# Feed-forward block of a four-layer graph network: full FP32 products replaced by products of rounded upper and lower parts, in a new order of work

## Chip, cores and metric

The kernel runs on one core of a Trainium2 chip. The metric is the device time of one execution in microseconds (us), lower is better.

## What is computed

The input is x, 32 graphs of 256 nodes with 256 features, and one adjacency matrix of 256 x 256 that all graphs share. Four layers follow each other, each closed by a residual sum and a layer normalisation without weights:

```python
x = layernorm(x + L0(x, adj))   # graph attention, 4 heads, then a second one with one head, then feed-forward
x = layernorm(x + L1(x, adj))   # messages: deg * (x Wi + b) + adj (x Wj)
x = layernorm(x + L2(x, adj))   # masked attention, 8 heads of 32
x = layernorm(x + L3(x, adj))   # messages, as L1
```

The change is in the end of L0, where `out` (256 x 256 for each graph) comes from the second graph attention:

```python
out = elu(gat_heads(h, adj, W_out, a_out))
ffn = maximum(out @ w1 + b1, 0.0) @ w2 + b2
y = ffn + out
return (y - mean(y)) / sqrt(var(y) + eps) * ln_gamma + ln_beta
```

## The kernel before

**Batches and stages.** A batch is one graph, and 32 of them go through the same steps. Everything of a batch lies in SBUF as tiles of 128 partitions x 2 x 256. The steps of a batch are spread over four to five turns of one software pipeline: `on(i, shift, step)` in the function `iteration` of each engine runs a step in turn i for batch i - shift. One turn of the steady state therefore holds one whole batch's worth of work, from five different batches. Each engine has its own list of steps, written out in a fixed order (from line 429 on POOL, 696 on ACT, 1083 on DVE, 1434 on PE, and `load_xt`, `load_x`, `store` on SP); engines meet by semaphores only, and within an engine nothing overtakes.

**Banks.** PSUM has 8 banks, and the table `BANKS` (line 25) gives each bank the tiles that pass through it in one turn, in order, with their shifts. Two counting semaphores for each bank say how many tiles were filled and how many were read; `filled`, `was_read` and `vacant` work out the count to wait for. The set `IMPLIED` names waits that other waits cover, and these are left out. Every instruction carries one wait; further ones are instructions of their own on its engine.

**Two kinds of product.** Most products are made by `product3` (line 1194): each operand is held as an FP32R upper part and the FP32R rest, and three products (upper by upper, upper by lower, lower by upper) are accumulated. ScalarE (ACT) writes the upper part (`activation(..., Copy)` to an FP32R tile) and VectorE (DVE) or GpSimd (POOL) the rest by a subtraction (`lower` line 868, `heads_lower` line 407, `xt_lower` line 363). A few products are plain FP32: the attention times values (`attend_3`, line 1390), `project_o` (line 1403), and the feed-forward block.

**Feed-forward block before.** After the second attention (`attend_2`) its tile `av_` is turned into `out2_t` in place, features on partitions, by `elu_relu_2`, `elu_exp_2` (ACT, lines 625 and 629) and `elu_2` (DVE, line 937). `feed_forward_1` (line 1302) makes four FP32 products of 128 x 256 into `hid`. `hidden` (ACT, line 641) adds the bias, applies the ReLU and writes to `hid`, which is `p2`. `feed_forward_2` (line 1313) makes, for each of four 128 x 128 parts of `y`, two FP32 products with `w2_s` and one FP32 product of `out2_t` with the identity matrix, which turns `out` round and adds it as the residual:

```python
for k in range(K):
    nc.tensor.matmul(part, hid[:, k, rows_cut(t)], w2_s[:, k, rows_cut(c)],
                     start=(k == 0), stop=False)
ins = nc.tensor.matmul(part, out2_t[:, c, rows_cut(t)], ident[:], start=False, stop=True)
```

`feed_forward_sum` and `stats_0` (DVE) follow in the same turn, `norm_0` in the next.

**Transpositions** (`transposes`, line 1209) turn four 128 x 128 squares of FP32 by TensorE: `turn_1` (4 a batch), `turn_2`, `turn_3` (8), `turn_x1`, `turn_x2`, `turn_x3`; `coeff_rows_2` (line 1293) turns two narrow ones. `pairs_2` (line 1247) makes the two logit squares of the second attention by two products of 4 rows, one after the other, into the two halves of the bank tile `e2_`; `logits_2`, `leaky_2`, `exp_2`, `inverse_2`, `probs_2` and `turn_2` follow.

Of the kernel before, what the change touches and what calls it, by code (L numbers as in the profile page):

```python
# [33 lines left out]
)  # L34

DEPTH = 4
# [6 lines left out]
        "filled last f", "filled last wh00", "filled last wh01", "filled last wh10",  # L43
    )),
    mybir.EngineType.Pool: frozenset(),
    mybir.EngineType.Activation: frozenset((
        "filled last a", "filled last a3", "filled last av0", "filled last av1", "filled last av2",
        "filled last av3", "filled last av_", "filled last e2_", "filled last e3", "filled last f",
# [3 lines left out]
        "filled last wh11", "filled last y", "filled t3_4", "filled wh00",  # L52
# [3 lines left out]
        "filled last t1_2", "filled last t1_3", "filled last t2_", "filled last t3_5", "filled last t3_6",  # L56
        "filled last t3_7", "filled last x2t", "filled last xt", "filled last y", "filled s3", "filled s5",
        "filled s6", "filled s7", "filled t1_1", "filled t3_1", "read last m0", "read last m1", "read m0",
# [6 lines left out]
        "vacant e1", "vacant e2", "vacant e2_", "vacant e3", "vacant f", "vacant f2", "vacant hid", "vacant k",  # L65
        "vacant m3_0", "vacant q", "vacant s0", "vacant s1", "vacant s4", "vacant s5", "vacant t2_",
        "vacant t3_5", "vacant t3_6", "vacant v", "vacant w2_1", "vacant wh01", "vacant wh10", "vacant wh11",
        "vacant x2t", "vacant x3t", "vacant xt",
# [4 lines left out]
class Banks:  # L73
# [27 lines left out]
    def filled(self, tile, b, last=""):  # L101
        return self.full[self.place[tile][0]], self.count(tile, b), f"filled {last}{tile}"

    def was_read(self, tile, b, last=""):
        return self.read[self.place[tile][0]], self.count(tile, b), f"read {last}{tile}"
# [15 lines left out]
def build(nc, x, xt, adj, adjt, w_heads, w_heads_t, w_out, w_out_t, a_columns, w1, w2, l1_wt, wq_t, wk_t, wv_t, wo_t,  # L121
# [4 lines left out]
    PT3 = 6  # L126
# [7 lines left out]
    with ExitStack() as ctx:  # L134
# [11 lines left out]
        def sem(name):  # L146
# [8 lines left out]
        w1_s, w2_s, wo_s = sb("w1_s", [P, K, D]), sb("w2_s", [P, K, D]), sb("wo_s", [P, K, D])  # L155
# [28 lines left out]
        coeff2 = sb("coeff2", [P, T, 4])  # L184
        p2 = sb("p2", [P, T, N])
# [3 lines left out]
        out2_t = sb("out2_t", [P, K, N])  # L189
# [7 lines left out]
        pt2_h, pt2_l = mj1_h, mj1_l  # L197
        q_h, q_l = lower_sb("q_h", [P, K, N]), lower_sb("q_l", [P, K, N])
# [26 lines left out]
        banks.setup_bank = 0  # L225
# [9 lines left out]
        l1_hi, l1_lo, adj_ready, qkv_hi, qkv_lo, l3_hi, l3_lo = (  # L235
            sem(n) for n in ("l1_hi", "l1_lo", "adj_ready", "qkv_hi", "qkv_lo", "l3_hi", "l3_lo"))
# [11 lines left out]
                                                         sem("elu2_exp"))  # L248
        yn_ready, scaled_ready, res1_ready = sem("yn_ready"), sem("scaled_ready"), sem("res1_ready")
# [36 lines left out]
        def _(sp):  # L286
# [8 lines left out]
            def load_rest():  # L295
# [12 lines left out]
                for dst, src in ((w1_s, w1), (w2_s, w2)):  # L308
                    sp.dma_start(dst[:], src.rearrange(tiled, p=P)).then_inc(loaded_ff, 16)
# [14 lines left out]
            def load_xt(b):  # L324


                for tile in ("wh00", "wh01", "wh10", "wh11", "f"):
                    wait(sp, banks.filled(tile, b - 1, "last "))
                sp.dma_start(xt_s[:], rows_of(xt, b)).then_inc(xt_loaded, 16)
# [10 lines left out]
            def iteration(i):  # L340
                once(i, 0, load_first)
                on(i, 0, load_xt)
                once(i, 0, load_rest)
                on(i, 1, load_x)
                on(i, 4, store)
# [5 lines left out]
        def _(pool):  # L351
# [59 lines left out]

            def x1_const(b):
                if b == 0:
                    pool.wait_ge(deg_ready, 1)
                wait(pool, banks.filled("xt", b))
                nc.gpsimd.tensor_tensor(x1[:], x1[:], l1_db[:], ALU.add).then_inc(x1b_ready, 1)

            def x2_const(b):
# [3 lines left out]
                wait(pool, banks.was_read("o", b - 1, "last "))  # L422
# [6 lines left out]
            def iteration(i):  # L429
                on(i, 2, residual_1)  # L430
                on(i, 3, probs_3, 0)
                on(i, 1, heads_lower, 0)
                on(i, 3, probs_3, 1)
                on(i, 2, inverse_root, 1)
                on(i, 3, probs_3, 2)
                on(i, 1, heads_lower, 1)
                on(i, 3, probs_3, 3)
                on(i, 2, x1_const)
                on(i, 1, heads_lower, 2)
                on(i, 1, heads_lower, 3)  # L440
# [10 lines left out]
                on(i, 4, inverse_root, 4)  # L451
                on(i, 0, probs_1, 1)
                on(i, 2, x2_const)
                on(i, 3, inverse_root, 3)
                on(i, 3, x3_const)
                on(i, 0, probs_1, 2)
                on(i, 1, inverse_root, 0)
                on(i, 0, probs_1, 3)
                on(i, 1, scale_gamma)

# [3 lines left out]
        def _(act):  # L464
# [46 lines left out]
            def xt_upper(b):  # L511
                act.wait_ge(xt_loaded, 16 * (b + 1))

                for tile in ("wh00", "wh01", "wh10", "wh11", "f"):
                    wait(act, banks.filled(tile, b - 1, "last "))
                nc.scalar.activation(xt_h[:], xt_s[:], ACT.Copy).then_inc(xt_hi, 1)

            def feats_copy(b, t, half):
                tile = f"wh{t}{half}"
                wait(act, banks.filled(tile, b))  # L520
                for h in (2 * half, 2 * half + 1):
                    wait(act, banks.filled(f"av{h}", b - 1, "last "))
# [14 lines left out]
            def coefficients_upper_2(b):  # L537
                coefficients_upper(b, "f2", 4, g2_query, banks.filled("e2_", b - 1), g2_hi)
# [13 lines left out]
            def query_key_2(b):  # L552
                query_key(b, "f2", 4, g2_query, g2_key, g2_ready)
# [14 lines left out]
            def leaky_2(b):  # L568
                leaky(p2[:], banks.was_read("e2_", b), leaky2_done)
# [15 lines left out]
            def probs_t_1(b, h):  # L585
                wait(act, banks.filled(f"t1_{h}", b))

                wait(act, banks.filled(f"av{h - 2}", b) if h >= 2 else banks.filled(f"av{h + 2}", b - 1, "last "))
                nc.scalar.activation(pt1_h[:, h % 2], banks.half(f"t1_{h}"), ACT.Copy).then_inc(pt1_hi, 1)

            def probs_t_2(b):
                wait(act, banks.filled("t2_", b))

                wait(act, banks.filled("av_", b - 1, "last "))
                wait(act, banks.filled("a", b - 1, "last "))
# [940 lines left out]
```

## Time and profile before

| what | value |
|---|---|
| median of 3 runs | 1722.65 us (1719.54 to 1723.21) |
| profiled execution | 1715.24 us |
| its span, first to last instruction | 1713.3 us |
| mean granted TensorE clock | 0.987 |
| TensorE matmul busy | 1642.0 us, 96% |
| ScalarE busy | 1373.1 us, 80% |
| VectorE busy | 1332.8 us, 78% |
| GpSimd busy | 1004.6 us, 59% |

A row of the timeline gives the start, the duration from first start to last end, the engine, line and operation, the names and shapes, and xN for N records merged into one row. Matmuls overlap: one begins long before the one ahead ends. What a group of them costs is therefore read from the start of its row to the start of the next one, not from durations. An FP32 product leaves two records, an FP32R product and a transposition one.

### The profile page before, as it was taken

To read this page: it belongs to the slowest core of one execution; us is meant where nothing else is said; L and a number is where in the kernel's file an instruction comes from. 1 tells how busy PE (TensorE), PEld (TensorE's weight loads), DVE (VectorE), ACT (ScalarE), POOL (GpSimd) and SP (SyncE) were. 2 spreads that over 40 slices of the span, in tenths; PEclk is the share of its full clock that TensorE was granted. 3 is DMA by queue.
4 is the path that set the end of the run, shared out by engine and by line. 5 is a ranking of instruction groups with operands and counts; after the bars stand their busy time and mean duration, and the time that the engine had idled before them with its cause. 6 is when DMAs were issued, how large, how long until landed. Compare 5 with 4: busy or idle time off the path is not lost.

```text
span 1713.3 us, 37727 instructions
## 1 busy us (share of the span) xinstructions
PE 1642.0 (96%) x13184; PEld 1443.3 (84%) x13184; DVE 1332.8 (78%) x4502; ACT 1373.1 (80%) x3755; POOL 1004.6 (59%) x937
## 2 busy tenths in 40 slices
PE   6789999999999999999999999999999999999985
PEld 5678898888889888889888888988888888888864
DVE  4467888877888887878888788888777888878774
ACT  4568888888888888888888888888888888888753
POOL 1356666555666555666655566665566665556643
PEclk9899999999999999999999999999999999999998
DMA  6000000000000000000000000000000000000000
GB/s 214 7 7 14 14 20 20 20 14 14 20 14 20 20 20 13 14 14 20 20 20 14 14 20 14 20 20 20 14 14 17 16 20 20 20 8 19 8 13 13
DMA packets 34348, 35.91 MB, mean 21 GB/s; under 512 B 2416, under 2 KB 33520, under 8 KB 34160
## 3 DMA queue, kind: packets, MB, share of 16 engines
q1 hardware_dynamic: 32416, 31.93, 6.1%
q8 instruction: 105, 1.72, 0.4%
q10 hardware_dynamic: 1744, 1.58, 0.3%
q14 instruction: 83, 0.68, 0.1%
HBM read 25.12 MB, written 8.39 MB: 20 GB/s over the span
## 4 chain that ended last, share of the span: by engine, by line
PE 79%; ACT 11%; DVE 5%; issue 3%; POOL 2%; DMA 1%; ACTq 0%; POOLq 0%; DVEq 0%
PE bank L1199 47%; PE bank L1216 12%; PE bank L1340 3%; PE bank L1321 3%; PE bank L1403 3%; PE bank L1376 3%; PE bank L1309 3%; DVE x L958 3%; ACT p L561 2%; ACT pt L602 2%; ACT g_key L543 2%; PE bank L1323 2%; ACT p L557 1%; ACT g_query L544 1%; ACT var_eps L509 1%
## 5 line engine op out<-in xcount | busy, mean ns | idle before, releaser
L375 POOL TENSOR_TENSOR p<-p,inv 128x512 f32<-128x512 f32 x416 | 444.2, 1068 | 358.1 <-DVE inv L923 356.0
L561 ACT ACTIVATE p<-p,nmax 128x256 f32<-128x256 f32 x832 | 414.0, 501 | 64.0 <-DVE nmax L889 56.0
L1216 PE MATMUL bank<-ident_s,p 128*128 128x128 f32 x1664 | 251.7, 278 | 8.9 <-POOL p L375 5.4
L1216 PEld LDWEIGHTS bank<-ident_s,p 128*128 128x128 f32 x1664 | 194.7, 142 | 41.5 <-POOL p L375 22.4
L889 DVE CUSTOM_DVE_ANT_0 p<-bank,att_mask 128x256 f32<-128x256 f32 x512 | 191.8, 416 | 21.5 <-PE bank L1216 14.7
L958 DVE TENSOR_SCALAR x<-x,mean_var,rstd 128x256 f32<-128x256 f32 x320 | 186.0, 623 | 28.8 <-POOL rstd L390 26.9
L390 POOL TENSOR_TENSOR rstd<-var_eps,minus_half 128x2 f32<-128x2 f32 x160 | 112.3, 702 | 153.5 <-ACT var_eps L509 153.5
L409 POOL TENSOR_TENSOR heads_l<-elu,heads_h 128x512 fp32r<-128x512 f32 x128 | 167.7, 1311 | 17.9 <-ACT heads_h L620 12.8
L889 DVE CUSTOM_DVE_ANT_0 p<-bank,gat_mask 128x256 f32<-128x256 f32 x320 | 122.4, 419 | 68.8 <-PE bank L1242 37.8
L1199 PE MATMUL bank<-pt_h,feats_h 128*128 128x256 f32 x512 | 153.1, 299 | 5.4 <-DVE pt_l L871 5.4
L561 ACT ACTIVATION_READ_ACCUMULATOR p<-p,nmax 128x1 f32 x832 | 158.2, 190 | 0.0
L1199 PE MATMUL bank<-wout_h,heads_h 128*128 128x258 f32 x512 | 148.1, 289 | 4.7 <-POOL heads_l L409 4.7
L602 ACT ACTIVATE pt<-bank 128x512 f32<-128x512 f32 x256 | 147.5, 577 | 4.5 <-PE bank L1216 4.5
L1199 PE MATMUL bank<-wout_l,heads_h 128*128 128x258 f32 x512 | 145.3, 284 | 0.0
L1199 PE MATMUL bank<-wout_h,heads_l 128*128 128x258 f32 x512 | 145.2, 284 | 0.0
L1199 PE MATMUL bank<-pt_h,feats_l 128*128 128x256 f32 x512 | 144.7, 283 | 0.0
L1199 PE MATMUL bank<-pt_l,feats_h 128*128 128x256 f32 x512 | 144.4, 282 | 0.0
L923 DVE RECIPROCAL inv<-sum 128x2 f32<-128x2 f32 x416 | 66.3, 159 | 75.2 <-ACT p L561 73.8
L948 DVE BATCH_NORM_STATS2 stats<-x 128x6 f32<-128x256 f32 x320 | 118.3, 410 | 2.7 <-POOL x L405 1.5
L1199 PE MATMUL bank<-wh_h,xt_h 128*128 128x512 f32 x256 | 118.3, 462 | 0.2 <-DVE wout_l L829 0.2
L1199 PEld LDWEIGHTS bank<-pt_h,feats_h 128*128 128x128 f32 x512 | 97.3, 190 | 12.0 <-DVE pt_l L871 6.4
L1199 PE MATMUL bank<-wh_h,xt_l 128*128 128x512 f32 x256 | 103.6, 405 | 0.0
(167 smaller groups left out, 5300.1 us busy)
## 6 DMA issues: line engine op xcount, KB each, us to landing
xt_l_given<-in_xt_dram SPq DMA_DIRECT2D x32, 256.0 KB, 2.7
x_s<-in_x_dram SPq DMA_DIRECT2D x32, 256.0 KB, 2.7
out_dram<-x SPq DMA_DIRECT2D x32, 256.0 KB, 2.2
wout_l_given<-in_w_out_dram SPq DMA_DIRECT2D x2, 512.0 KB, 8.7
l_l_given<-in_l_wt_dram SPq DMA_DIRECT2D x4, 256.0 KB, 8.2
rows<-in_row_vectors_dram SPq DMA_DIRECT2D x1, 640.0 KB, 9.1
wh_l_given<-in_w_heads_dram ACTq DMA_DIRECT2D x2, 256.0 KB, 4.6
wh_l_given<-in_w_heads_dram SPq DMA_DIRECT2D x2, 256.0 KB, 4.2
```

The source lines that it names most:

```text
L375: nc.gpsimd.tensor_tensor(probs, probs, spread(inv), ALU.mult).then_inc(done, 1)
L390: nc.gpsimd.tensor_tensor(rstd[:, i], var_eps[:, i], minus_half[:], ALU.pow).then_inc(rstd_ready[i], 1)
L409: nc.gpsimd.tensor_tensor(heads_l[:, 2 * h:2 * h + 2], elu1[:, h % 2], heads_h[:, 2 * h:2 * h + 2].bitcast(F32), ALU.subtract).then_inc(he ...
L561: last = nc.scalar.activation(probs[:, t], probs[:, t], ACT.Exp, bias=nmax[:, t:t + 1], scale=scale, accum_out=sums[:, t:t + 1])
L602: nc.scalar.activation(pt3[:, h % PT3], banks.half(f"t3_{h}"), ACT.Copy)\
L889: last = nc.vector.tensor_tensor_reduce(e[:, t], banks.half(tile)[:, t], mask[:, t], 1.0, 3e38, ALU.add, ALU.min, low[:, t:t + 1])
L923: nc.vector.reciprocal(inv, sums).then_inc(ready, 1)
L948: last = nc.vector.bn_stats(stats[:, i, t], src[:, t])
L958: last = nc.vector.tensor_scalar(buf[:, t], buf[:, t], mean_var[:, i, t, 0:1], rstd[:, i, t:t + 1], ALU.subtract, ALU.mult)
L1199: ins = nc.tensor.matmul(out_ap, a(k), c(k), start=(n == 0), stop=(n == 3 * tiles - 1))
L1216: ins = nc.tensor.transpose(banks.half(tile)[:, k, rows_cut(t)], src[:, t, rows_cut(k)], ident[:])
L1309: ins = nc.tensor.matmul(banks.half("hid")[:, m], w1_s[:, k, rows_cut(m)], out2_t[:, k], start=(k == 0), stop=(k == K - 1))
```

## The change

The feed-forward block is made from upper and lower parts. `w1_s` and `w2_s` become `w1_h`, `w1_l`, `w2_h`, `w2_l`, split once by ACT (`s_ff`) and DVE (`s_ffl`). For each batch ACT gets two more copies (`elu_upper_2`, `hidden_upper`), POOL one more subtraction (`elu_lower_2`), DVE one (`hidden_lower`). The residual is no longer four FP32 products with the identity behind the products with `w2`, but four transpositions ahead of them, which open the accumulation of `y`; `elu_lower_2` waits for them, since `out2_l` lies where `out2_t` does. The parts lie in tiles that exist (`out2_h` is `pt2_l`, `hid_h` is `pt2_h`, `hid_l` is `p2`), so `probs_t_2` and `mj1_upper` wait for `y`. `pairs_2` makes its two products in two row tiles of the array and two banks. The number of `pt3` buffers goes from 6 to 5. The banks' table, the order of every engine's list and the set `IMPLIED` are new. `filled` and `was_read` no longer put "last" in a wait's name, while the set keeps many names with "last" in them.

```diff
-    PT3 = 6
+    PT3 = 5
-        w1_s, w2_s, wo_s = sb("w1_s", [P, K, D]), sb("w2_s", [P, K, D]), sb("wo_s", [P, K, D])
+        w1_h, w1_l = sb("w1_h", [P, K, D], F32R), lower_sb("w1_l", [P, K, D])
+        w2_h, w2_l = sb("w2_h", [P, K, D], F32R), lower_sb("w2_l", [P, K, D])
+        out2_l = lower_sb("out2_l", [P, K, N])
+        out2_t = given["out2_l"]
+        out2_h = pt2_l
+        hid_h = pt2_h
...
+            def elu_lower_2(b):                                   # POOL
+                pool.wait_ge(elu2_hi, b + 1)
+                pool.wait_ge(out2_turned, b + 1)
+                nc.gpsimd.tensor_tensor(out2_l[:], out2_t[:], out2_h[:].bitcast(F32), ALU.subtract).then_inc(elu2_lo, 1)
...
             def probs_t_2(b):                                     # ACT
...
+                wait(act, banks.filled("y", b - 1))
+            def elu_upper_2(b):
+                wait(act, banks.was_read("av_", b))
+                upper(out2_h[:], out2_t[:], elu2_hi)
+            def hidden_upper(b):
+                wait(act, banks.was_read("hid", b))
+                upper(hid_h[:], p2[:], hidden_hi)
...
+            def hidden_lower(b):                                  # DVE
+                dve.wait_ge(hidden_hi, b + 1)
+                nc.vector.tensor_tensor(hid_l[:], p2[:], hid_h[:].bitcast(F32), ALU.subtract).then_inc(hidden_lo, 1)
...
             def pairs_2(b):                                       # PE
-                for t in range(T):
-                    ins = nc.tensor.matmul(banks.half("e2_")[:, t], g2_query[0:4, rows_cut(t)], g2_key[0:4, :],
-                                           start=True, stop=True, tile_position=(0, 0))
+                for t, tile in enumerate(("e2a", "e2b")):
+                    at = 32 * t
+                    nc.tensor.matmul(banks.ap(tile)[:, 0:N], g2_query[at:at + 4, rows_cut(t)], g2_key[at:at + 4, :],
+                                     start=True, stop=True, tile_position=(at, 0)).then_inc(banks.filled(tile, b)[0], 1)
...
             def feed_forward_1(b):
+                pe.wait_ge(elu2_lo, b + 1)
                 for m in range(K):
-                    for k in range(K):
-                        ins = nc.tensor.matmul(banks.half("hid")[:, m], w1_s[:, k, rows_cut(m)], out2_t[:, k],
-                                               start=(k == 0), stop=(k == K - 1))
+                    ins = product3(banks.half("hid")[:, m], parts(w1_h, w1_l, rows_cut(m)), parts(out2_h, out2_l))
-            def feed_forward_2(b):
-                wait(pe, banks.was_read("hid", b))
+            def residual(b):
+                wait(pe, banks.was_read("av_", b))
                 wait(pe, banks.vacant("y", b))
                 for t in range(T):
                     for c in range(K):
-                        part = banks.half("y")[:, t, rows_cut(c)]
-                        for k in range(K):
-                            nc.tensor.matmul(part, hid[:, k, rows_cut(t)], w2_s[:, k, rows_cut(c)],
-                                             start=(k == 0), stop=False)
-                        ins = nc.tensor.matmul(part, out2_t[:, c, rows_cut(t)], ident[:], start=False, stop=True)
+                        ins = nc.tensor.matmul(banks.half("y")[:, t, rows_cut(c)], out2_t[:, c, rows_cut(t)], ident[:],
+                                               start=t == c == 0, stop=False, is_transpose=True)
+                ins.then_inc(out2_turned, 1)
+            def feed_forward_2(b):
+                pe.wait_ge(hidden_lo, b + 1)
+                for t in range(T):
+                    ins = product3(banks.half("y")[:, t], parts(hid_h, hid_l, rows_cut(t)), parts(w2_h, w2_l),
+                                   start=False, stop=t == T - 1)
```

The new order of one turn on PE, with shifts: turn_1 2 (1), own_and_messages_3 0 (4), project_1 1 1 (1), own_and_messages_3 1 (4), turn_1 3 (1), turn_3 0, attend_1 2 (1), project_v, turn_3 1, attend_1 3 (1), scores 1, turn_x1 (2), turn_3 2, aggregate_3 (4), turn_3 3, own_and_messages_1 1 and 0 (2), project_2 0 (1), turn_3 4, project_2 1 (1), coeff_rows_1 (0), turn_3 5, coeff_rows_2 (1), aggregate_1 (2), attend_3 0, turn_3 6, pairs_2 (1), project_1 0 0 (0), pairs_1 (0), turn_3 7, project_1 0 1 (0), attend_3 1, turn_2 (1), turn_x2 (2), project_o, attend_2 (1), project_qk q (2), turn_1 0 (0), project_qk k (2), **residual** (1), turn_1 1 (0), project_1 1 0 (0), **feed_forward_1** (1), turn_x3, attend_1 0 (0), scores 0 (2), **feed_forward_2** (1), attend_1 1 (0). Steps without a shift have 3.

On the other engines, around the block: POOL runs probs_1 1, inverse_root 3, **elu_lower_2**, probs_1 2. ACT runs elu_relu_2, elu_exp_2, queries, variance 3, **elu_upper_2**, leaky_1 2, probs_t_1 0, exp_1 2, probs_t_1 1, feats_copy 1 0, keys, hidden, **hidden_upper**, x3t_upper. DVE runs stats_3, elu_2, then later keys_lower, negated_max_1 3, **hidden_lower**, inverse_1 2, and feed_forward_sum and stats_0 early in the next turn.

## Rows read from the trace of the kernel before

**Rows 1.** The page: busy time by engine

```profile
PE 1642.0 (96%) x13184; PEld 1443.3 (84%) x13184; DVE 1332.8 (78%) x4502; ACT 1373.1 (80%) x3755; POOL 1004.6 (59%) x937
```

**Rows 2.** Busy time by stretch (us, PE, PEld, DVE, ACT, POOL, clock): a turn, the filling

```profile
811.46:861.92 50.46, 50.21 (x412) 44.40 (x411) 41.19 (x141) 42.47 (x118) 31.22 (x30) 1.00 0.06 17
...
50.00:100.00 50.00, 39.96 (x221) 33.71 (x222) 26.20 (x68) 29.61 (x70) 20.76 (x18) 0.83 0.04 11
```

**Rows 3.** Waits of PE's weight loads over ten turns, 811.46 to 1316 (total, times, longest)

```profile
PEld bank L1216 <- DVE x L958: 6.9, 10, 0.7
PEld bank L1216 <- POOL p L375: 4.1, 10, 0.4
```

**Rows 4.** Timeline of PE through the feed-forward block

```profile
826.24 0.60 PE L1216 MATMUL bank<-ident_s,p 128*128 128x128 f32 x4
826.67 1.89 PE L1309 MATMUL bank<-out_t,w_s 128*128 128x256 f32 x8
828.22 0.58 PE L1199 MATMUL bank<-wh_h,xt_h 128*128 128x512 f32 x1
...
829.80 0.61 PE L1321 MATMUL bank<-w_s,p 128*128 128x128 f32 x4
830.24 0.39 PE L1323 MATMUL bank<-ident_s,out_t 128*128 128x128 f32 x2
...
832.47 0.60 PE L1216 MATMUL bank<-ident_s,x 128*128 128x128 f32 x4
```

**Rows 5.** Timeline of PE: first of 12, first of 6, transpositions, next

```profile
838.71 0.28 PE L1199 MATMUL bank<-pt_h,feats_h 128*128 128x256 f32 x1
...
840.13 0.39 PE L1199 MATMUL bank<-l_h,x3t_h 128*128 128x512 f32 x1
...
841.53 0.60 PE L1216 MATMUL bank<-ident_s,p 128*128 128x128 f32 x4
841.88 0.36 PE L1199 MATMUL bank<-pt_h,feats_h 128*128 128x256 f32 x1
```

**Rows 6.** Timeline of PE from coeff_rows_2 to turn_x2

```profile
810.44 0.38 PE L1299 MATMUL bank<-ident_s,coeff 128*4 128x128 f32 x2
...
811.46 1.07 PE L1390 MATMUL bank<-pt,v_s 128*32 128x256 f32 x16
812.46 1.09 PE L1216 MATMUL bank<-ident_s,p 128*128 128x128 f32 x8
813.49 0.50 PE L1251 MATMUL bank<-g_key,g_query 4*128 4x256 f32 x2
...
818.86 0.66 PE L1216 MATMUL bank<-ident_s,x 128*128 128x128 f32 x4 [0.25 <-DVE x L958]
```

**Rows 7.** Timelines of single steps: query_key_2's end, attend_2's start, elu_2, elu_relu_1, x3_const

```profile
812.56 0.58 ACT L544 ACTIVATE g_query<-g_query,select_s 4x256 fp32r<-4x256 f32 x1
...
821.88 0.36 PE L1199 MATMUL bank<-mj_h,feats_h 128*128 128x256 f32 x1
...
825.81 0.68 DVE L937 SCALAR_TENSOR_TENSOR out_t<-out_t,bank 128x512 f32<-128x512 f32 x1
...
837.14 0.19 ACT L561 ACTIVATION_READ_ACCUMULATOR p<-p,nmax 128x1 f32 x1
837.23 0.58 ACT L609 ACTIVATE elu<-bank 128x512 f32<-128x512 f32 x1
...
833.16 1.29 POOL L427 TENSOR_TENSOR x<-x,l_db 128x512 f32<-128x512 f32 x1 [2.75 <-PE bank L1216]
```

**Rows 8.** Groups by line: a copy of ACT, a subtraction of POOL (busy, mean ns, idle before)

```profile
L620 ACT ACTIVATE heads_h<-elu 128x512 fp32r<-128x512 f32 x128 | 80.5, 629 | 27.8 <-DVE elu L937 27.8
...
L409 POOL TENSOR_TENSOR heads_l<-elu,heads_h 128x512 fp32r<-128x512 f32 x128 | 167.7, 1311 | 17.9 <-ACT heads_h L620 12.8
```

**Rows 9.** Timeline of PE in the filling, at the lower clock

```profile
64.36 0.63 PE L1199 MATMUL bank<-wh_h,xt_h 128*128 128x512 f32 x1
64.78 0.63 PE L1199 MATMUL bank<-wh_l,xt_h 128*128 128x512 f32 x1
```

More of the change, by code:

```diff
@@ L99, in count, with filled, was_read @@
         return b * len(shifts) + (len(shifts) * shifts[i] - sum(shifts) + i + 1)
[L101 to L105, printed above, removed]
+    def filled(self, tile, b):
+        return self.full[self.place[tile][0]], self.count(tile, b), "filled " + tile
+    def was_read(self, tile, b):
+        return self.read[self.place[tile][0]], self.count(tile, b), "read " + tile
     def vacant(self, tile, b):
@@ L327, in load_xt @@
                 for tile in ("wh00", "wh01", "wh10", "wh11", "f"):
-                    wait(sp, banks.filled(tile, b - 1, "last "))
+                    wait(sp, banks.filled(tile, b - 1))
                 sp.dma_start(xt_s[:], rows_of(xt, b)).then_inc(xt_loaded, 16)
@@ L341, in iteration @@
                 once(i, 0, load_first)
[L342 to L345, printed above, removed]
+                on(i, 5, load_x)
+                on(i, 4, load_xt)
+                once(i, 4, load_rest)
+                on(i, 8, store)
             pipeline(iteration)
@@ L514, in xt_upper @@
                 for tile in ("wh00", "wh01", "wh10", "wh11", "f"):
-                    wait(act, banks.filled(tile, b - 1, "last "))
+                    wait(act, banks.filled(tile, b - 1))
                 nc.scalar.activation(xt_h[:], xt_s[:], ACT.Copy).then_inc(xt_hi, 1)
@@ L521, in feats_copy @@
                 for h in (2 * half, 2 * half + 1):
-                    wait(act, banks.filled(f"av{h}", b - 1, "last "))
+                    wait(act, banks.filled(f"av{h}", b - 1))
                 nc.scalar.activation(feats_h[:, t, half * 512:(half + 1) * 512], banks.ap(tile)[:], ACT.Copy)\
@@ L586, in probs_t_1 @@
                 wait(act, banks.filled(f"t1_{h}", b))
-                wait(act, banks.filled(f"av{h - 2}", b) if h >= 2 else banks.filled(f"av{h + 2}", b - 1, "last "))
+                wait(act, banks.filled(f"av{h - 2}", b) if h >= 2 else banks.filled(f"av{h + 2}", b - 1))
                 nc.scalar.activation(pt1_h[:, h % 2], banks.half(f"t1_{h}"), ACT.Copy).then_inc(pt1_hi, 1)
@@ L599, in probs_t_3 @@
                 wait(act, banks.filled(f"t3_{h}", b))
-                wait(act, banks.filled("o0", b) if h >= PT3 else banks.filled("o1" if h < HM - PT3 else "o0", b - 1, "last "))
+                wait(act, banks.filled("o0", b) if h >= PT3 else banks.filled("o1" if h < HM - PT3 else "o0", b - 1))
                 nc.scalar.activation(pt3[:, h % PT3], banks.half(f"t3_{h}"), ACT.Copy)\
@@ L623, in elu_relu_2 @@
                 wait(act, banks.filled("av_", b))
-                wait(act, banks.filled("y", b - 1, "last "))
+                wait(act, banks.filled("y", b - 1))
                 nc.scalar.activation(out2_t[:], banks.half("av_"), ACT.Relu, scale=-1.0).then_inc(elu2_relu, 1)
@@ L654, in qk_upper @@
                 for h in (3, 7):
-                    wait(act, banks.filled(f"s{h}", b - 1, "last "))
+                    wait(act, banks.filled(f"s{h}", b - 1))
                 for m in range(K):
@@ L667, in x1t_upper @@
                 for tile in ("q", "k", "v"):
-                    wait(act, banks.filled(tile, b - 1, "last "))
+                    wait(act, banks.filled(tile, b - 1))
                 nc.scalar.activation(xrt_h[:], banks.half("xt"), ACT.Copy).then_inc(x1t_hi, 1)
@@ L1011, in messages_1 @@
                 wait(dve, (x2b_ready, b))
-                wait(dve, banks.filled("x2t", b - 1, "last "))
+                wait(dve, banks.filled("x2t", b - 1))
                 messages(b, f"m{t}", t, mj1_l, mj1_h, mj1_hi, x1, x1b_ready, x2)
@@ L1020, in values @@
                 for g in range(2):
-                    wait(dve, banks.filled(f"o{g}", b - 1, "last "))
+                    wait(dve, banks.filled(f"o{g}", b - 1))
                 nc.vector.tensor_tensor(v_s[:], banks.half("v"), rows[:, BV, :].unsqueeze(1).broadcast_to([P, T, D]),
@@ L1434, in iteration @@
             def iteration(i):
+                on(i, 1, turn_1, 2)
+                on(i, 4, own_and_messages_3, 0)
+                on(i, 1, project_1, 1, 1)
+                on(i, 4, own_and_messages_3, 1)
+                on(i, 1, turn_1, 3)
+                on(i, 3, turn_3, 0)
                 on(i, 1, attend_1, 2)
-                on(i, 3, turn_3, 0)
                 on(i, 3, project_v)
@@ L1460, in iteration @@
                 on(i, 0, pairs_1)
+                on(i, 3, turn_3, 7)
+                on(i, 0, project_1, 0, 1)
                 on(i, 3, attend_3, 1)
-                on(i, 0, project_1, 0, 1)
+                on(i, 1, turn_2)
+                on(i, 2, turn_x2)
+                on(i, 3, project_o)
+                on(i, 1, attend_2)
+                on(i, 2, project_qk, "q", 0)
                 once(i, 0, s_wa2)
-                on(i, 2, turn_x2)
-                on(i, 1, turn_2)
-                on(i, 3, project_o)
                 on(i, 0, turn_1, 0)
-                on(i, 1, attend_2)
                 on(i, 2, project_qk, "k", 1)
-                on(i, 2, project_qk, "q", 0)
+                on(i, 1, residual)
                 on(i, 0, turn_1, 1)
+                on(i, 0, project_1, 1, 0)
                 on(i, 1, feed_forward_1)
-                on(i, 0, project_1, 1, 0)
+                on(i, 3, turn_x3)
+                on(i, 0, attend_1, 0)
+                on(i, 2, scores, 0)
                 on(i, 1, feed_forward_2)
-                on(i, 3, turn_x3)
-                on(i, 0, project_1, 1, 1)
-                on(i, 2, scores, 0)
-                on(i, 0, attend_1, 0)
-                on(i, 0, turn_1, 2)
-                on(i, 3, own_and_messages_3, 0)
                 on(i, 0, attend_1, 1)
-                on(i, 3, own_and_messages_3, 1)
-                on(i, 0, turn_1, 3)
             pipeline(iteration)
```

343 lines of the change are left out of this document (185 added, 158 removed), and 19 rows, old and new, of tables (BANKS, IMPLIED).

## Prediction

> **What bounds the kernel now.** I read the page first: matmuls are busy for 1642.0 us of 1713.3, no other engine above 80% [rows 1]. Then one turn of the steady state, 811.46 to 861.92, between two starts of attend_3: 50.46 us, PE busy for 50.21, at a clock of 1.00 (2.4 GHz), ACT 42.47, DVE 41.19, POOL 31.22 [rows 2]. 32 turns of 50.46 are 1614.7 us; the other 98.6 are filling and draining, where PE idles (39.96 busy of 50 in one stretch [rows 2]). The waits then show how little PE waits in a turn: 0.25 us ahead of turn_x2, for norm_2 [rows 6], and a weight load of turn_3 6 held for 0.41 by a normalisation of POOL [rows 3]. So the kernel is as long as its instructions take on PE, and a change is worth what it takes off PE's list, as long as the others keep up. Since matmuls overlap, I price each group from its start to the next group's start.
>
> **Feed-forward on PE, removed.** feed_forward_1: 826.67 to 828.22, 1.55 us. The project_1 behind it takes 829.80 - 828.22 = 1.58 where six such products with no switch behind a transposition or FP32 take 841.53 - 840.13 = 1.40 [rows 4, 5]: 0.18 more, which I charge to the switch. feed_forward_2: 829.80 to 832.47, 2.67. The transpositions ahead of an FP32 product take 0.43 (826.24 to 826.67) and ahead of an FP32R one 0.35 (841.53 to 841.88): 0.08. Sum 4.48.
>
> **Added on PE.** 24 FP32R products of 128 x 256. Twelve take 840.13 - 838.71 = 1.42, so 24 take 2.84 [rows 5]. Both groups stand next to other FP32R products (project_1 1 0, attend_1 1), so I charge no switch. The residual is four transpositions right ahead of turn_1 1's four: 0.35 [rows 5]. Sum 3.19, gain **1.29 us** a turn.
>
> Here a rule of the skill can be weighed. A product with the identity in FP32 leaves two records and costs 2 x 2.67/24 = 0.22 us [rows 4]; a transposition costs 0.35/4 = 0.09 [rows 5], so 2.5 times less. The Trainium skill ("TensorE: Matmul & The Clock Gate", Terms) says that the transpose mode is four times faster for FP32; by it the residual would be 0.22 instead of 0.35, worth 4 us more over 32 batches. The trace decides, and the sum keeps 0.35.
>
> **pairs_2.** Two products in turn take 0.42 with their switches (813.49 to 813.91 is the span up to the next project_1; its row lasts 0.50 [rows 6]). In separate row tiles they can run side by side, and one product's 0.12 (1.42/12 [rows 5]) goes. Between nothing and 0.12 I take 0.10. Wider coeff_rows_2 and its ACT and DVE steps have 36 rows instead of 4, of the same length along the free side: nothing.
>
> **Order on PE.** turn_x2's wait of 0.25 should go: norm_2 moves ahead of logits_1 0, and turn_x2 goes behind turn_2 and attend_3 1. turn_3 6 and 7 together take 813.49 - 812.46 = 1.03 [rows 6] where two groups at 0.35 and one switch of 0.08 would take 0.78; of the 0.25 over I take 0.15 as the wait for POOL, which goes since turn_3 7 stands later. Switches: groups of transpositions go from 14 to 13 a turn, and attend_3 1 is followed by transpositions rather than FP32R products: 0.05 to 0.1, I take 0.08. Together 0.48. All gains: 1.29 + 0.10 + 0.48 = **1.87 us** a turn.
>
> **New waits of PE.** Two places are tight. (a) pairs_2 needs query_key_2. Now that step ends at 813.14, 2.70 after coeff_rows_2's start at 810.44, and PE arrives only at 813.49, since coeff_rows_1 stands between [rows 6, 7]. Afterwards coeff_rows_2 (0.14), aggregate_1 (8 x 0.12 = 0.95 and a switch), attend_3 0 (1.00) and turn_3 6 (0.43) make about 2.6: PE is 0.1 to 0.3 early. (b) feed_forward_1 needs elu_lower_2, which waits for the residual. POOL starts 0.69 after the start of four transpositions (832.47 to 833.16 [rows 4, 7]) and takes 1.31 [rows 8]: 2.0, and some 0.1 for the signal. PE has residual 0.35, turn_1 1 0.35 and project_1 1 0 1.49: 2.19. Just covered, while POOL and elu_upper_2 are on time. The residual itself stands some 4.8 us behind attend_2's start (1.5 + 1.42 + 0.35 + 1.5), and elu_2 now ends 4.6 us behind it (821.88 to 826.49 [rows 7]). For (a), (b) and what I can't see I take off 0.3; bounds 0 and 1.2 (a POOL step late by its own length). Net **1.57 us**, x 32 = 50.
>
> **The other engines.** ACT gets two copies, 0.63 each by their group [rows 8]: 42.47 + 1.26 = 43.7 of the 48.9 that a turn is to last. Some 40 waits a batch on ACT and a dozen on DVE come back, because their names in the set have "last" and the waits no longer do; all ask for things long done. Now elu_relu_1, with a second wait as an instruction of its own, starts 0.09 after the start of a read of the accumulator that lasts 0.19 [rows 7], so such a wait hides behind work under way: I cost them at nothing. If that cover were gone, at 0.09 each they would be 3.6 us, and ACT at 47.3 would still be under 48.9, but without room. DVE gets one subtraction (0.68 as elu_2 of the same size [rows 7]): 41.9. POOL gets one (1.31): 32.5. feed_forward_sum moves to the next turn's beginning; its bank is wanted by own_and_messages_3 1, four groups (1.4 us and more each, but for turn_1 2) after feed_forward_2. hidden, hidden_upper and hidden_lower (0.8 + 0.6 + 0.7) are covered by turn_x3, attend_1 0 and scores 0 (0.35 + 1.5 + 0.9 + switches). mj1_upper's new wait for y is for a tile filled most of a turn earlier. Loads stay as they were: SP's list keeps its order but for load_x standing ahead of load_xt, whose queue is all but empty.
>
> **Filling and draining.** The block's chain gets four steps longer (0.63 + 1.31 + 0.63 + 0.68 = 3.3 us) and its products 1.3 shorter; each counts about once at each end, less what other batches hide there; splitting w1 and w2 adds two copies and two subtractions once. Between -3 and +5, I take +1.
>
> **Sum.** 1715.24 - 50 + 1 = 1666 for an execution like the profiled one. That one was 7.4 us under the median of the runs; I take the median down by the same 49: **1673 us**.
>
> **Rivals.**
> (1) *Forecast*: PE stays the bound and keeps its gain, 1656 to 1686. Chance 0.76. For it: PE has nothing else to wait for, and 1.29 of the 1.87 is arithmetic of rows.
> (2) *The gain is spent on new waits*: 1.0 us a turn at pairs_2 or feed_forward_1 beyond my 0.3, and ACT's returned waits in the worst places. 1673 + 32 = 1705; from 1686 to 1718. Chance 0.14. For it: ACT goes from 84% to 89% of a turn, and the whole layout is new.
> (3) *Slower, by one mechanism*: feed_forward_1 waits for POOL. elu_lower_2 stands behind probs_1 1 and inverse_root 3 in POOL's list, and inverse_root 3 behind variance 3 and stats_3. If that chain makes it late by more than 1.9 us a turn, the gain is gone; at 2.5 us the time is 1723 + (2.5 - 1.87) x 32 = 1743. Behind it turn_1 2 would wait as well, since probs_1 2 comes next on POOL. Against it: POOL is idle for 19 us of a turn [rows 2], and stats_3 now stands ahead of elu_2. Chance 0.06.
> (4) *The clock*. The turn has 66 transpositions now and runs at 1.00 [rows 2]; four FP32 products become transpositions. If TensorE fell to 1.2 GHz from the residual to feed_forward_1's end (3.6 us), that stretch would go at the pitch of the filling's lower clock, 64.78 - 64.36 = 0.42 for a product of 512 columns against 1.40/6 = 0.23 [rows 5, 9]: 3 us a turn, 1673 + 96 = 1769. Chance 0.01. The Trainium skill (same page, "Part 4: PE-mode transpose") says that the full clock does not engage for transposes, which speaks against this change; the trace, with 1.00 through eight transpositions in a row, does not bear it out.
> (5) *It does nothing that can be told from noise*: 0.03.
>
> **Chances.** Over 0.2% (3.4 us, about what a measurement of this kernel can tell from no change) faster: 0.76 + 0.14 = 0.90; within: 0.03; slower: 0.07. The range takes the forecast's and the better half of (2): 1655 to 1700.
>
> **What would show it.** Right: 24 more FP32R records of 128 x 256 and no L1321 or L1323 records; the two halves of the block 1.42 each; a turn of 48.7 to 49.1 us with PE busy all but 0.5; turn_x2 without its wait. Wrong: PE waits of over 0.5 a turn for POOL's out2_l or ACT's g2 query; a turn of 50 us; ACT with gaps ahead of instructions for which nothing was late; a clock under 1.00 in the steady state.

## The result

The changed kernel takes 1711.3 us (median of 7 runs) against 1722.65 us on the same chip: a ratio of 0.9945, with a 95% interval of 0.9927 to 0.9964. It is faster, by 11 us where 49 were forecast, and it lies above the stated range of 1655 to 1700. Its profiled execution spans 1709.5 us against 1713.3.

The page and one turn of the steady state (between two starts of attend_3 0; columns as in [rows 2]):

```profile
PE 1617.0 (95%) x13056; PEld 1415.2 (83%) x13056; DVE 1360.7 (80%) x4537; ACT 1417.4 (83%) x3821; POOL 1035.9 (61%) x969
```

```profile
710.22:760.20 49.98, 49.31 (x408) 43.44 (x406) 42.07 (x142) 43.81 (x120) 32.18 (x30) 1.00 0.06 18
```

A turn is 50.0 us instead of 50.46 [rows 2]; the forecast was 48.9. PE's matmuls are busy for 25 us less over the run, and yet PE, which had nearly no gap in a turn before, now stands for 0.67 us of it. From the first project_o to the 29th, the kernel before takes 1412.2 us and the changed one 1399.9; what lies before and behind these 28 turns grew from 301.1 to 309.6.

The stretch around feed_forward_1 in the timeline of PE, and the same stretch on VectorE and GpSimd:

```profile
724.64 0.60 PE L1371 MATMUL bank<-ident_s,out_l_given 128*128 128x128 f32 x4
725.07 0.60 PE L1265 MATMUL bank<-ident_s,p 128*128 128x128 f32 x4
725.43 0.48 PE L1248 MATMUL bank<-wh_h,xt_h 128*128 128x512 f32 x1
...
727.66 0.35 PE L1248 MATMUL bank<-mj_l,w_h 128*128 128x256 f32 x1 [0.59 <-DVE low L928]
...
729.17 0.60 PE L1265 MATMUL bank<-ident_s,x 128*128 128x128 f32 x4
```

```profile
725.08 1.75 DVE L1005 TENSOR_SCALAR x<-x,mean_var,rstd 128x256 f32<-128x256 f32 x2
725.38 1.29 POOL L425 TENSOR_TENSOR out_l<-out_l_given,mj_l 128x512 fp32r<-128x512 f32 x1 [0.62 <-PE bank L1371]
...
726.75 0.41 DVE L928 CUSTOM_DVE_ANT_0 p<-bank,gat_mask 128x256 f32<-128x256 f32 x1
...
727.09 0.41 DVE L928 CUSTOM_DVE_ANT_0 p<-bank,gat_mask 128x256 f32<-128x256 f32 x1
```

The residual and turn_1 1 stand at 724.64 and 725.07, project_1 1 0 at 725.43. Its six products should be followed at 726.92, 1.49 later, but feed_forward_1 starts at 727.66: 0.74 us late. GpSimd's elu_lower_2 (L425) had ended at 726.67, so it was not that. The row names VectorE's L928, which is logits_1 3. The table of banks says why: its seventh row holds `("e3", 0), ("hid", 1)`, so `hid` is vacant only when logits_1 3 has read `e3`. And logits_1 3 now stands behind norm_3 (L1005), whose two instructions last 1.75 us. In the kernel before, `hid` lay behind `e2`, and logits_1 3 stood ahead of norm_3.

A second wait stands at turn_x1. Timelines of PE and of VectorE:

```profile
746.21 0.66 PE L1265 MATMUL bank<-ident_s,x 128*128 128x128 f32 x4
746.95 0.63 PE L1265 MATMUL bank<-ident_s,p 128*128 128x128 f32 x4
747.33 0.37 PE L1396 MATMUL bank<-mj_h,adjt_r 128*128 128x256 f32 x1
```

```profile
746.14 0.67 DVE L1069 TENSOR_TENSOR v_s<-bank,rows 128x512 f32<-128x512 f32 x1
```

From turn_x1 to turn_3 2 it takes 0.74. The first of two groups of four transpositions side by side takes 0.43 where nothing is late (the residual, 724.64 to 725.07), so 0.31 of this is a wait. In the same bank, `t3_2` comes right behind `v`, and `values` (L1069) reads `v` only until 746.81. It did so in the old table too, but there scores 1 and aggregate_3 stood on PE between turn_x1 and turn_3 2. A third delay seems to lie at pairs_2: turn_3 6 takes 0.62 (711.29 to 711.91), and pairs_2 starts when query_key_2 is done. How much of this is a wait, e7 shows.

```profile
711.29 0.66 PE L1265 MATMUL bank<-ident_s,p 128*128 128x128 f32 x4
711.91 0.38 PE L1303 MATMUL bank<-g_key,g_query 4*128 4x256 f32 x2
712.22 0.50 PE L1248 MATMUL bank<-wh_h,xt_h 128*128 128x512 f32 x1
```

### The profile page after: what moved, and what is told of

Same layout as the page of the kernel before. It is cut to its first block, busy times and chain, and to the rows that moved or that the text cites. A ratio compares the mean times of both kernels' runs of the same rounds, so it can differ in the third digit from the quotient of the medians.

```text
span 1709.5 us, 38937 instructions
## 1 busy us (share of the span) xinstructions
PE 1617.0 (95%) x13056; PEld 1415.2 (83%) x13056; DVE 1360.7 (80%) x4537; ACT 1417.4 (83%) x3821; POOL 1035.9 (61%) x969
## 4 chain that ended last, share of the span: by engine, by line
PE 75%; DVE 13%; issue 6%; ACT 4%; DMA 1%; POOL 1%; ACTq 0%; DVEq 0%; POOLq 0%
PE bank L1248 50%; PE bank L1265 12%; PE bank L1446 4%; PE bank L1396 3%; PE bank L1432 3%; DVE p L928 3%; DVE x L1005 2%; DVE stats L995 1%; DVE q_l L1120 1%; DVE xrt_l L910 1%; DVE x L1077 1%; ACT feats_h L544 1%; PE bank L1291 1%; ACT xrt_h L705 1%; DVE out_l_given L980 1%
## 5 line engine op out<-in xcount | busy, mean ns | idle before, releaser
L385 POOL TENSOR_TENSOR p<-p,inv 128x512 f32<-128x512 f32 x384 | 408.4, 1068 | 422.0 <-DVE inv L966 421.7
L582 ACT ACTIVATE p<-p,nmax 128x256 f32<-128x256 f32 x768 | 382.2, 502 | 42.9 <-DVE nmax L928 39.9
L1265 PE MATMUL bank<-ident_s,p 128*128 128x128 f32 x1536 | 231.8, 277 | 15.4 <-DVE pt_l L910 5.8
L1005 DVE TENSOR_SCALAR x<-x,mean_var,rstd 128x256 f32<-128x256 f32 x320 | 191.8, 642 | 36.8 <-POOL rstd L400 36.6
L1265 PEld LDWEIGHTS bank<-ident_s,p 128*128 128x128 f32 x1536 | 174.6, 141 | 47.0 <-issue 31.7
L928 DVE CUSTOM_DVE_ANT_0 p<-bank,att_mask 128x256 f32<-128x256 f32 x512 | 190.6, 414 | 0.6 <-PE bank L1432 0.5
L582 ACT ACTIVATION_READ_ACCUMULATOR p<-p,nmax 128x1 f32 x768 | 147.7, 192 | 0.0
L1248 PE MATMUL bank<-wh_h,xt_h 128*128 128x512 f32 x256 | 112.1, 438 | 0.0
L544 ACT ACTIVATE feats_h<-bank 128x512 fp32r<-128x512 f32 x128 | 76.4, 598 | 42.4 <-PE bank L1248 39.3
L928 DVE CUSTOM_DVE_ANT_0 p<-bank,gat_mask 128x256 f32<-128x256 f32 x256 | 97.8, 419 | 10.1 <-PE bank L1291 6.8
L1248 PEld LDWEIGHTS bank<-wout_h,heads_h 128*128 128x128 f32 x512 | 98.0, 191 | 6.5 <-issue 4.8
```

Source lines behind the costliest of these rows:

```text
L385: nc.gpsimd.tensor_tensor(probs, probs, spread(inv), ALU.mult).then_inc(done, 1)
L544: nc.scalar.activation(feats_h[:, t, half * 512:(half + 1) * 512], banks.ap(tile)[:], ACT.Copy)\
L582: last = nc.scalar.activation(probs[:, t], probs[:, t], ACT.Exp, bias=nmax[:, t:t + 1], scale=scale, accum_out=sums[:, t:t + 1])
L928: last = nc.vector.tensor_tensor_reduce(e[:, t], banks.half(tile)[:, t], mask[:, t], 1.0, 3e38, ALU.add, ALU.min, low[:, t:t + 1])
L1005: last = nc.vector.tensor_scalar(buf[:, t], buf[:, t], mean_var[:, i, t, 0:1], rstd[:, i, t:t + 1], ALU.subtract, ALU.mult)
L1248: ins = nc.tensor.matmul(out_ap, a(k), c(k), start=start and n == 0, stop=stop and n == 3 * tiles - 1)
```

## The experiments

Theory A: most of the missing 38 us are waits for banks that VectorE frees late, with norm_3 lengthened by GpSimd's new subtraction (theory C). Its rivals are that GpSimd's chain is late (B), that the returned waits cost time, that VectorE is too busy in any order, and that the four new steps cost as much as the products save. In the following, a turn is the mean distance between two starts of project_o over the 28 turns of the steady state (50.44 before, 50.0 changed), and ratios are against the kernel before on the same chip.

**e1: logits_1 3 ahead of norm_3 on VectorE.**

```diff
-                on(i, 3, norm_3)
                 once(i, 0, s_wa2e)
                 on(i, 0, logits_1, 3)
+                on(i, 3, norm_3)
```

> Changed kernel with logits_1 3 ahead of norm_3 in VectorE's list, nothing else. Theory A (feed_forward_1 waits for its bank: e3 lies ahead of hid in the bank, and logits_1 3, which reads e3, stands behind norm_3 on VectorE): the 0.59 us of idle ahead of feed_forward_1 goes, the group of project_1 1 0 falls from 2.23 to 1.5 us, the turn from 49.97 to 49.25, the time from 1711 to about 1688. Theory B (it waits for GpSimd's elu_lower_2): the wait stays and the time stays within 3 us of 1711.

Ratio 0.9904 (0.9889 to 0.9920), turn 49.58. Timelines of PE and VectorE:

```profile
720.30 0.43 DVE L928 CUSTOM_DVE_ANT_0 p<-bank,gat_mask 128x256 f32<-128x256 f32 x1 [0.69 <-PE bank L1265]
...
721.00 0.73 DVE L1005 TENSOR_SCALAR x<-x,mean_var,rstd 128x256 f32<-128x256 f32 x2
...
722.79 0.60 PE L1265 MATMUL bank<-ident_s,x 128*128 128x128 f32 x4
723.58 0.39 PE L1248 MATMUL bank<-pt_h,feats_h 128*128 128x256 f32 x1 [0.19 <-DVE feats_l L895]
```

The wait ahead of feed_forward_1 is gone (project_1 1 0 takes 1.48), which settles A against B: elu_lower_2 was left as it is. But only 0.4 us a turn came of it, not 0.74. VectorE stood idle for 0.69 ahead of logits_1 3, which needs turn_1 1, and everything behind it slid: turn_x3 to attend_1 0 takes 0.79 instead of 0.35. That half of the expectation was wrong: the turn was to be 49.25. norm_3 starts here 0.13 us before elu_lower_2 ends, and takes 0.73.

**e6: VectorE's idle time filled.** feats_lower 0 1 goes ahead as well.

```diff
-                on(i, 3, norm_3)
                 once(i, 0, s_wa2e)
-                on(i, 0, logits_1, 3)
                 on(i, 0, feats_lower, 0, 1)
+                on(i, 0, logits_1, 3)
+                on(i, 3, norm_3)
```

> Changed kernel with feats_lower 0 1 and logits_1 3 ahead of norm_3 on VectorE. e1 left VectorE idle for 0.69 us ahead of logits_1 3 and then made turn_x3 and attend_1 0 wait (0.79 instead of 0.35, and 0.19) for steps behind it. Theory A' (VectorE's order of these four steps is all that was late): the idle is filled, both waits go, turn 49.1, against 49.57 in e1 and 49.97; time 25 us under the changed kernel. Rival (VectorE is too busy in this stretch whatever its order): turn 49.5, as e1.

Ratio 0.9803 (0.9780 to 0.9825), turn 49.11, as expected. In ten turns PE has no wait left for these steps. So the order of these three steps (norm_3, logits_1 3, feats_lower 0 1) was all that was late there: 0.89 us a turn, 28 us over 32 batches.

**e4: products in full FP32, layout kept.** `w1` and `w2` as they are loaded, each product with 256 columns; elu_upper_2, elu_lower_2, hidden_upper and hidden_lower are left out, the residual's transpositions stay.

```diff
-                    ins = product3(banks.half("hid")[:, m], parts(w1_h, w1_l, rows_cut(m)), parts(out2_h, out2_l))
+                    for k in range(K):
+                        ins = nc.tensor.matmul(banks.half("hid")[:, m], given["w1_l"][:, k, rows_cut(m)], out2_t[:, k],
+                                               start=(k == 0), stop=(k == K - 1))
...
-                    ins = product3(banks.half("y")[:, t], parts(hid_h, hid_l, rows_cut(t)), parts(w2_h, w2_l),
-                                   start=False, stop=t == T - 1)
+                    for k in range(K):
+                        ins = nc.tensor.matmul(banks.half("y")[:, t], hid[:, k, rows_cut(t)], given["w2_l"][:, k],
+                                               start=False, stop=(t == T - 1 and k == K - 1))
```

> Changed kernel, with its layout and with the residual by transpositions, but the products with w1 and w2 again in full FP32 (each with 256 columns), without the four steps that make upper and lower parts. On TensorE feed_forward_1 costs 1.73 instead of 1.42 and feed_forward_2 1.9 instead of 1.43 with its switch: 0.8 us a turn more. Theory A: norm_3 no longer runs beside a GpSimd subtraction, logits_1 3 is early and the wait of 0.6 ahead of feed_forward_1 goes: the turn ends within 0.2 of 49.97 and the time within 8 us of 1711. Rival (the four steps cost nothing): the turn is 50.8, the time 1735.

Ratio 0.9929 (0.9914 to 0.9944), turn 49.74, which is 0.23 under the 49.97 of the expectation and so just outside its 0.2. In this layout and order the split products bring nothing: with dearer products and without the four steps the kernel is as fast as the changed one. The timeline of VectorE shows what the steps cost:

```profile
727.40 0.73 DVE L993 TENSOR_SCALAR x<-x,mean_var,rstd 128x256 f32<-128x256 f32 x2
728.05 0.42 DVE L916 CUSTOM_DVE_ANT_0 p<-bank,gat_mask 128x256 f32<-128x256 f32 x1
```

norm_3 takes 0.73 us, not 1.75, logits_1 3 follows at once, and feed_forward_1 starts 1.47 behind project_1 1 0, without a wait. All four steps are gone here, so it takes e5 to say which of them lengthened norm_3.

**e5: elu_lower_2 on VectorE, ahead of norm_3.** The same subtraction by `nc.vector`, in VectorE's list; GpSimd's step is gone.

> Changed kernel with elu_lower_2 on VectorE, right ahead of norm_3, instead of on GpSimd. Theory C (norm_3's two instructions take twice their time because GpSimd's elu_lower_2 runs beside them): norm_3 falls from 1.75 us to 0.73, elu_lower_2 costs VectorE 0.6, so that logits_1 3 ends 0.4 us earlier and the idle ahead of feed_forward_1 falls from 0.59 to 0.2 or less: turn 49.6, time 10 us under the changed kernel or less. Rival (norm_3 is long for another reason, such as a late rstd): norm_3 keeps 1.75, the idle grows to over 1.1, turn 50.5.

Ratio 0.9912 (0.9888 to 0.9936), turn 49.79 where 49.6 was expected. Timelines of VectorE and PE:

```profile
721.82 0.69 DVE L986 TENSOR_TENSOR out_l<-out_l_given,mj_l 128x512 fp32r<-128x512 f32 x1 [0.17 <-PE bank L1371]
722.43 0.73 DVE L1004 TENSOR_SCALAR x<-x,mean_var,rstd 128x256 f32<-128x256 f32 x2
```

```profile
723.99 0.36 PE L1248 MATMUL bank<-mj_l,w_h 128*128 128x256 f32 x1 [0.45 <-DVE low L922]
```

norm_3 is at 0.73 with the products unchanged, so C holds: it is GpSimd's instruction beside it that lengthens it. The idle ahead of feed_forward_1 fell only to 0.45, not to 0.2: the subtraction itself now stands ahead of logits_1 3 and waited 0.17 for the residual.

**e2: aggregate_3 ahead of turn_3 2 on PE**, and the same kernel again beside e9, as e10.

```diff
-                on(i, 3, turn_3, 2)
-                once(i, 0, s_wa)
                 on(i, 4, aggregate_3)
+                on(i, 3, turn_3, 2)
+                once(i, 0, s_wa)
```

> Changed kernel with aggregate_3 ahead of turn_3 2 in TensorE's list. Theory A (turn_3 2 waits for its bank, whose tile v is read by values on VectorE behind norm_1): the 0.74 us from turn_x1 to turn_3 2 falls to 0.35, and the turn by up to 0.38, the time by up to 12 us. If turn_3 2 instead waited for GpSimd's probabilities or for something that slips with it, the wait only moves behind aggregate_3 and the time stays.

> The kernel of e2 once more, now beside e9 on the same chip, to set the two orders apart: without the VectorE order the wait ahead of feed_forward_1 stays, turn 49.7, and e9 is 27 us faster.

Ratios 0.9924 (0.9911 to 0.9938) and 0.9916 (0.9892 to 0.9941), turn 49.72 and 49.70. turn_x1 takes 0.41 now instead of 0.74, and turn_3 2 and 3, side by side behind aggregate_3, 0.79 instead of 0.38 and 0.35: 0.27 us a turn. The 0.38 of the expectation counted as wait what two groups side by side cost anyway. e9 was 28 us faster than e10 (27 expected).

**e3: the names with "last" again**, so that the set `IMPLIED` leaves out the waits it was meant to.

```diff
-    def filled(self, tile, b):
-        return self.full[self.place[tile][0]], self.count(tile, b), "filled " + tile
+    def filled(self, tile, b, last=""):
+        return self.full[self.place[tile][0]], self.count(tile, b), f"filled {last}{tile}"
...
-                    wait(act, banks.filled(tile, b - 1))
+                    wait(act, banks.filled(tile, b - 1, "last "))
```

> Changed kernel with the names of waits with last in them again, so that the set leaves out the waits that it was meant to leave out (some 40 a batch on ScalarE, a dozen on VectorE). If waits for things long done cost nothing: within 3 us of 1711. Rival (they cost ScalarE or VectorE time that ends at TensorE): 5 to 20 us less.

Ratio 0.9951 (0.9938 to 0.9964), turn 49.95. The page counts 37728 instructions instead of 38937, some 38 fewer a batch, and the time is that of the changed kernel. So waits for things long done cost this kernel nothing that can be measured, even with ACT busy for 88% of a turn.

**e7, e8, e9, e11: together.** e7 is e6 with e2's order and with query_key_2 ahead of query_key_1 on ACT, e8 is e4 with these three orders, e9 is e7 without the ACT order, e11 is e4 with e9's two orders.

> e6 with aggregate_3 ahead of turn_3 2 on TensorE (e2) and query_key_2 ahead of query_key_1 on ScalarE, so that pairs_2 doesn't wait for its 0.2 us. If the three waits are apart from each other: turn 49.1 - 0.25 - 0.2 = 48.65, which is what the prediction's prices of TensorE's work give without any new wait, and the time about 40 us under the changed kernel. If they feed the same backlog of VectorE, the turn stays above 49.

> e4 (products with w1 and w2 in full FP32, none of the four steps for upper and lower parts) with the three orders of e7. With TensorE free of waits the arithmetic of the split products should show: 0.8 us a turn more than e7, 25 us. Rival (the four steps cost as much as the products save): the same as e7 within 5 us.

> e7 without its change on ScalarE: feats_lower 0 1 and logits_1 3 ahead of norm_3 on VectorE, aggregate_3 ahead of turn_3 2 on TensorE. In e7's trace the order of query_key_2 and query_key_1 only moved a wait from pairs_2 to pairs_1 (0.22 us there) and let project_o and the project_1 ahead of pairs_1 take 0.3 more, while aggregate_3 saved its 0.25. So without it: turn 48.85, against 49.1 in e6 and e7, time 8 us under e6. Rival (aggregate_3's saving is given back elsewhere as well): turn 49.1.

> e9 with the products with w1 and w2 in full FP32 and without the four steps for upper and lower parts (as e4). TensorE has no wait in e9's turn but 0.2 at pairs_2, so the price of the products should stand undiluted: feed_forward_1 1.73 against 1.42, feed_forward_2 1.65 against 1.43, switches 0.1 to 0.2: turn 49.5 against 48.85, time 20 us above e9. Rival (VectorE, ScalarE and GpSimd, rid of the four steps, give it back): within 5 us of e9.

| kernel | turn, us | ratio to before | interval |
|---|---|---|---|
| changed | 50.0 | 0.9945 | 0.9927 to 0.9964 |
| e6 | 49.11 | 0.9803 | 0.9780 to 0.9825 |
| e7 | 49.11 | 0.9821 | 0.9796 to 0.9845 |
| e8 | 49.73 | 0.9904 | 0.9884 to 0.9924 |
| e9 | 48.86 | 0.9766 | 0.9746 to 0.9786 |
| e11 | 49.50 | 0.9873 | 0.9848 to 0.9897 |

e7 missed its 48.65. Its trace of PE shows a new wait at pairs_1; below it are the steps of ScalarE ahead of it:

```profile
748.77 0.38 PE L1303 MATMUL bank<-g_key,g_query 4*128 4x256 f32 x2
749.08 0.50 PE L1248 MATMUL bank<-wh_h,xt_h 128*128 128x512 f32 x1
...
750.97 0.51 PE L1291 MATMUL bank<-g_key,g_query 4*128 4x256 f32 x8 [0.22 <-ACT att_t L693]
```

```profile
747.33 0.60 ACT L564 ACTIVATE g_key<-g_query,select_s 36x256 fp32r<-36x256 f32 x1 [0.54 <-DVE g_query L922]
747.84 0.59 ACT L565 ACTIVATE g_query<-g_query,select_s 36x256 fp32r<-36x256 f32 x1
...
748.82 0.59 ACT L565 ACTIVATE g_query<-g_query,select_s 128x256 fp32r<-128x256 f32 x1
...
750.46 0.37 ACT L693 ACTIVATE att_t<-bank 128x256 f32<-128x256 f32 x1
```

query_key_2, moved ahead, leaves ScalarE idle for 0.54 until its data come, and everything behind it slides. query_key_1 is done at 749.41, early enough; what pairs_1 waits for is again a bank: `e1` lies behind `o0`, which att_copy 0 (L693) reads until 750.83. The project_1 ahead of pairs_1 takes 1.89 instead of 1.60. And pairs_2 gained next to nothing: query_key_2 is done at 748.43, 0.34 before pairs_2 starts, and turn_3 6 still takes 0.58 (748.19 to 748.77). So of the 0.62 in the changed kernel only some 0.03 was a wait for query_key_2. That makes 0.3 lost for 0.03 won, while e2's order kept its 0.25. e9 leaves the ACT order out and lands where that reading puts it, at 48.86. e8 came out 0.62 a turn and 13 us above e7, where 0.8 and 25 us were expected. Stretches of 50 us inside the steady state, of the changed kernel and of e9:

```profile
700.00:750.00 50.00, 49.33 (x408) 43.45 (x407) 42.09 (x142) 43.84 (x121) 32.23 (x31) 1.00 0.06 17
```

```profile
700.00:750.00 50.00, 50.00 (x412) 44.24 (x410) 41.96 (x146) 44.79 (x123) 32.73 (x31) 1.00 0.06 18
```

PE is busy for all of e9's stretch. e9 runs in 1677.5 us against 1718.0 for the kernel before, 40 us less, and is the fastest version. e11 takes 1696.9 beside 1717.7, with a turn 0.64 longer than e9's: with TensorE free of the two long waits, the split products are worth 0.64 x 32 = 20 us (18 by the two ratios). They were worth nothing in the changed kernel.

## Why the prediction missed

**The prices of TensorE's work: nearly right.** The gross saving of 1.87 us gives a turn of 50.46 - 1.87 = 48.59. e9, with PE busy for the whole of a turn, has 48.86, so the prices were some 0.25 us a turn too good, 8 us in all. Two terms of the sum account for most of it. The residual took 0.43 instead of 0.35: side by side, two groups of transpositions cost a switch too. And parting turn_3 6 from turn_3 7 was to save 0.15, but they take 0.62 and 0.41 where they took 1.03. The rest is small or came as priced: feed_forward_2 took 1.54 us (732.02 to 733.56), 0.12 more than priced, since the switch behind scores 0 falls to it now, and the attend_1 behind it takes less by about as much; turn_x2's wait went, and pairs_2 fell from 0.42 to 0.31.

**"New waits of PE": the step that failed.** It allowed 0.3 us a turn. The changed kernel's turn is 50.0 - 48.86 = 1.14 longer than that of e9, and nearly all of it is the cost of waits for two banks: 0.74 us ahead of feed_forward_1 and 0.07 more for its first product, 0.31 ahead of turn_3 2. Place (a), pairs_2, was named, but it cost some 0.03 and not 0.1 to 0.3: what looks like a wait there is there in e7 too, where query_key_2 is early. Place (b), feed_forward_1, was named for the wrong reason: I followed the data (residual, elu_lower_2) and found it just covered, as it was, since elu_lower_2 ended 0.25 us before feed_forward_1 could have started. I did not follow the bank. `hid` lies behind `e3` in the new table, and `t3_2` behind `v` in both, and `e3` and `v` are read by VectorE steps that stand behind a normalisation. The new lists put logits_1 3 behind norm_3 on VectorE, and turn_3 2 right behind turn_x1 on PE. All this could be read in the two kernels. e1, e6 and e2 show what it cost.

**"The other engines": the second miss.** I added elu_lower_2 to GpSimd's and hidden_lower to VectorE's busy time and found room. But a GpSimd instruction that starts beside VectorE's norm steps doubles them. The rows were there in the trace of before: the first has GpSimd's normalisation beside it, the last has not:

```profile
817.35 1.46 DVE L958 TENSOR_SCALAR x<-x,mean_var,rstd 128x256 f32<-128x256 f32 x2
...
821.37 0.73 DVE L958 TENSOR_SCALAR x<-x,mean_var,rstd 128x256 f32<-128x256 f32 x2
```

```profile
817.46 1.20 POOL L375 TENSOR_TENSOR p<-p,inv 128x512 f32<-128x512 f32 x1 [3.09 <-DVE inv L923]
```

Of the 30 normalisations in 300 us of the trace of before, the 12 with no GpSimd tensor operation beside them take 0.73 to 0.74 us, the other 18 take 1.44 to 1.46. So elu_lower_2 cost not only its own 1.3 us on an engine with room, but a further 1.0 us on VectorE, at the very step ahead of logits_1 3. The norm_1 that holds up `values` is a long one too, 1.44 us, but so it is in the kernel before. The long ones end 0.15 us after the GpSimd instruction does (818.81 and 818.66 here, 726.83 and 726.67 in the changed kernel), as if held until its end. The Trainium skill ("SBUF — State Buffer", "Who interferes with whom") has the rule: `tensor_scalar` in a 2-port mode contends with GpSimd, and whoever issues first gets the shared pair for the whole instruction. The trace agrees as far as it goes (0.73 against 1.44 us, and the end 0.15 us behind GpSimd's); in which mode the two ran, no run shows. I had not weighed it. The busy times themselves came as forecast: 43.8, 42.1 and 32.2 us a turn for ACT, DVE and POOL, against 43.7, 41.9 and 32.5.

**"Filling and draining": mis-sized.** Forecast +1 us; all that lies outside 28 turns grew by 8.5, though the shorter turns alone should have made it 2 less. The first project_o came at 168.6 instead of 164.1 us, and the stretch behind the 29th took 141.0 instead of 137.0. A single profile says little on the first part: e2 and e10 are the same kernel, and their first project_o comes at 166.8 and 172.1. In all twelve profiles of this layout what lies outside the 28 turns is longer than before (303.5 to 312.2 us against 301.1), but its cause was not separated. It stays open.

**Costs taken as nothing.** The returned waits: right, by e3. Two steps more on ACT: covered, since PE is busy all the time in e9 with them in place.

**The rivals.** Rival (2), new waits that eat some 1 us a turn, is what came; it was given a chance of 0.14. Its own price of 1705 was close and feed_forward_1 was one of its two places, but not for the reason that it had in mind, and its suspicion of ACT was wrong. The range ended at 1700 and left the worse half of it out. Rivals (3) and (4) did not come: GpSimd's chain was on time, and the granted clock stayed at 1.00 in the steady state.

## What to carry to other kernels

When buffers pass from tile to tile, each step has two chains, the data's and the buffer's; read the new table of buffers against the new order of the engine that frees them, and not the data alone. Before adding work to an engine with room, look whether its instructions already lengthen another engine's, in pairs of rows of the same operation with and without it. A saving on the engine that bounds the kernel shows only after the waits are gone: here the same products were worth nothing or 20 us, by the order of three steps on VectorE and of two on TensorE.

## What the runs showed of the hardware

Two `tensor_scalar` instructions of 128 x 256 FP32 from SBUF to SBUF take 0.73 us on VectorE, and 1.44 to 1.80 us if a GpSimd operation on 128 x 512 from SBUF starts beside them (in the steady state of all profiles). In e1, where only the last 0.13 us of one lay beside them, they took 0.73. Additional semaphore waits that are already met, some 38 a batch as instructions of their own and most of them on ScalarE, cost nothing measurable (e3). Putting two groups of four transpositions next to each other ahead of FP32R products saves nothing: together they take 0.79 us and the first product behind them 0.09 more than the next, and two apart take 0.35 with 0.09 more behind each, 0.88 us either way.
